# Third feed-forward stage: ScalarE rounds the odd units of the up part, GpSimd the even ones

## Chip, cores and metric

The program runs on 1 core of one Trainium2 chip. The time is the device time of one execution in microseconds (us), and the kernel before is given by the median of three runs. The engines are TensorE (PE), VectorE (DVE), ScalarE (ACT), GpSimd (POOL) and SyncE (SP), which issues the DMAs.

## What is computed

The reference applies four blocks to `x` of 4 x 1024 tokens and 256 columns: an attention over a context of 77 tokens, a feed-forward block, a second attention and a mixture of 8 experts. The change lies in the feed-forward block, which quantises its activations on a grid of 16 bits whose step follows from the largest magnitude of the whole tensor:

```
def act_qdq(x):
    qmax = 2.0 ** (ACT_BITS - 1) - 1.0
    scale = jnp.maximum(jnp.max(jnp.abs(x)) / qmax, 1e-12)
    return jnp.clip(jnp.round(x / scale), -qmax - 1.0, qmax) * scale
x = act_qdq(x)
up = act_qdq(x @ lpbq_dequant(w_up).T)
gate = act_qdq(x @ lpbq_dequant(w_gate).T)
sig = fixed_qdq_u16(jax.nn.sigmoid(gate))
gate = act_qdq(gate * sig)
o = act_qdq(gate * up)
return o @ lpbq_dequant(w_down).T
```

Each `act_qdq` needs the maximum of a whole tensor before any of its elements can be rounded, so the block falls into stages that end with a maximum over everything.

## The kernel before

The function `ffn` (from L1488) works on the 768 x 4096 hidden values as 24 units of 128 x 1024 numbers. It has four stages, each a block of instruction lists, one per engine, that meet at the end of the block.

* **Stage 1** makes the gate part and keeps it on the chip in `G`, 24 units side by side.
* **Stage 2** makes the up part on TensorE, writes its units to memory (`up_scratch`), applies the sigmoid to the gate units, and finds the maxima of the up part and of the gated part. At its end SP starts the loads of the first four up units into the four buffers `f_ul` (`ul` in the code).
* **Stage 3**, where the change is, multiplies the two parts. For each unit u: ScalarE turns the gate unit into integers, `ints(u)` (L1889, from `G` to one of two buffers `f_gq`). GpSimd rounds the up unit in place, `rounded(u)` (L1970): times the factor `kup`, plus the constant ROUND = 12582912, which leaves a number whose low bits are the rounded integer. VectorE does `product(u)` (L1989): subtracts ROUND from the up unit, multiplies with `f_gq`, and writes into `G`; right after it, it takes the largest magnitude of the unit before, `largest(u - 1)` (L1996).
* **Stage 4** rounds the products and multiplies with the down matrix.

Stage 3 carries a second job in the same instruction lists: `Prepare1` (`p1`) folds the key and value matrices of the second attention, in 8 steps m of 2 heads. For each m TensorE makes a key product (L553) and a value product (L563); VectorE multiplies each by the mask (L624, L631); GpSimd adds the null key and the null value (L638, L643); TensorE multiplies with the query and output matrices (`folded_key` L577, `folded_value` L588), transposing pieces of the query matrix on the way (L541); ScalarE copies the results out of PSUM (`key_out` L609, `query_out` L598, `value_out` L618), and SP stores them to memory (L501, L506).

The order on each engine is written out by hand. One step m of ScalarE takes three units:

```
for m in range(NM):
    p1.key_out(act, m, 0)
    p1.key_out(act, m, 1)
    if 3 * m + 2 < NU:
        ints(3 * m + 2)
    if m >= 1:
        p1.value_out(act, m - 1, 0)
    p1.key_out(act, m, 2)
    if 3 * m + 3 < NU:
        ints(3 * m + 3)
    ...
```

then `key_out(m, 3)`, `value_out(m - 1, 1)` and `ints(3m + 4)`; `query_out` for the next step is inside the last two `key_out`. After the last step come `value_out` of step 7, twice. VectorE's step is product(3m), mask of the values, product(3m + 1), mask of the next keys, product(3m + 2). GpSimd's step is rounded(3m + 2), null value, rounded(3m + 3), null key of the next step, rounded(3m + 4), so it runs up to some units ahead of the products. TensorE's step is value product, next key product, folded_key 0 and 1, folded_value 0 of the step before, folded_key 2 and 3, folded_value 1 of the step before; each folded_value waits for the `value_out` before it, which frees its PSUM banks. SP waits in one queue: the load of unit u waits for product(u - 4), which frees its buffer, and the stores of p1 stand between the loads. `ints(u)` from u = 2 on waits for product(u - 2), since there are two buffers `f_gq`.

At the end of stage 3 TensorE waits for the last `value_out`, and then spreads the maximum of the products (L1625, L1635), from which VectorE works out the factor of stage 4.

Of the kernel before, what the change touches and what calls it, by code (L numbers as in the profile page):

```python
# [12 lines left out]
ACT = mybir.ActivationFunctionType  # L13
# [3 lines left out]
P = 128  # L17
# [1470 lines left out]
def ffn(nc, sem, retired, sbuf, xs, c):  # L1488
# [12 lines left out]
    NU, UW = 24, 1024  # L1501
# [4 lines left out]
    ROUND = 12582912.0  # L1506

    def s(n):
        return sem("f_" + n)
# [3 lines left out]
    s_hs, s_b = [s("hs0"), s("hs1")], [s("b0"), s("b1")]  # L1513
    s_um, s_ue, s_ua, s_uw = s("um"), s("ue"), s("ua"), [s("uw0"), s("uw1")]
    s_gq, s_sg, s_cap, s_su, s_g2, s_am2 = s("gq"), s("sg"), s("cap"), s("su"), s("g2"), s("am2")
    s_ul, s_uq, s_g3, s_pr, s_am3 = [s(f"ul{i}") for i in range(4)], s("uq"), s("g3"), s("pr"), s("am3")
    s_oq, s_oh, s_ol, s_dn, s_x2 = s("oq"), s("oh"), s("ol"), s("dn"), s("x2")

    uscr = nc.dram_tensor("up_scratch", (NU, P, UW), F32, kind="Internal").ap()
# [1 line left out]
    with ExitStack() as st:  # L1521
        wTh, wTl, dTh, dTl = c["wTh"], c["wTl"], c["dTh"], c["dTl"]
        sc = sbuf(st, "sc", [P, 24])
        loc = sbuf(st, "loc", [P, 5])
        gmax = sbuf(st, "gmax", [P, 5])
        amt = sbuf(st, "amt", [P, NCH * MF])
# [2 lines left out]
        am3 = sbuf(st, "am3", [P, NU])  # L1529
# [42 lines left out]
        ul = [r3(f"f_ul{i}", [P, UW]) for i in range(4)]  # L1572
# [6 lines left out]
        def unit(n):  # L1579
            return G[:, bass.ds(n * UW, UW)]  # L1580
# [11 lines left out]
        def load(sp, t):  # L1592
            sp.dma_start(ul[t.t0 % 4][:], uscr[bass.ds(t.n, 1)].rearrange("u p n -> p (u n)")
                         ).then_inc(s_ul[t.t0 % 4], 16)
# [13 lines left out]
        def link(dve, instruction):  # L1608

            instruction.then_inc(s_sc, 1)  # L1610
            links[0] += 1
            dve.wait_ge(s_sc, links[0])
# [25 lines left out]
        with nc.Block() as block:  # L1638
            @block.sync
            def _(sp):  # L1640
                retired.clear(sp)

                def store(t):
                    for i, (h_, ready) in enumerate(((hh, s_hh), (hl, s_hl))):
                        sp.wait_ge(ready, t.of(lambda n: 2 * n + 2))
                        sp.dma_start(hscr[bass.ds(t.n * 2 + i, 1)].rearrange("u p n -> p (u n)"),
                                     h_[t.p][:].rearrange("p k n -> p (k n)").bitcast(F32)).then_inc(s_hs[t.p], 16)
                pipeline(sp, store, 0, NCH - 1, 2, 5)
                for i in range(2):
                    load_h(sp, At(i))  # L1650
                for i in range(2):
                    sp.wait_ge(s_hs[i], 32 * NCH // 2)
# [229 lines left out]
        with nc.Block() as block:  # L1882
            NM = p1.NM
            @block.scalar
            def _(act):
                def ints(u):
                    if u >= 2:
                        act.wait_ge(s_pr, u - 1)
                    act.activation(gq[u % 2][:], unit(u), ACT.Copy, scale=ksl).then_inc(s_g3, 1)  # L1889

                ints(0)
                ints(1)
                p1.key_scale(act)
                for k in range(KT):
                    act.wait_ge(p1.s_T, k + 1)
                    p1.query_out(act, 0, k)
# [10 lines that stand above are left out]
                    p1.key_out(act, m, 3)  # L1907
                    if m >= 1:
                        p1.value_out(act, m - 1, 1)
                    if 3 * m + 4 < NU:  # L1910
                        ints(3 * m + 4)
                p1.value_out(act, NM - 1, 0)
                p1.value_out(act, NM - 1, 1)

            @block.sync
            def _(sp):
                def more(u):
                    if u < NU:
                        sp.wait_ge(s_pr, u - 3)
                        load(sp, At(u))  # L1920
                for m in range(NM):
                    more(3 * m + 4)
                    if m >= 2:
                        p1.store_values(sp, m - 2, 1)
                        p1.load_out(sp, m)
                    more(3 * m + 5)
                    if m >= 1:
                        p1.store_keys(sp, m - 1)
                    if m + 2 < NM:
                        p1.load_values(sp, m + 2)  # L1930
                    if m % 2 == 1 and m < NM - 3:
                        p1.load_keys(sp, m // 2 + 2)
                    more(3 * m + 6)
                    if m >= 1:
                        p1.store_values(sp, m - 1, 0)
                p1.store_keys(sp, NM - 1)
                p1.store_values(sp, NM - 2, 1)
                p1.store_values(sp, NM - 1, 0)
                p1.store_values(sp, NM - 1, 1)

            @block.tensor
            def _(pe):
                p1.query_T(pe, 0, 0)
                p1.query_T(pe, 0, 1)
                p1.key_product(pe, 0)
                for m in range(NM):
                    p1.value_product(pe, m)
                    if m + 1 < NM:
                        p1.key_product(pe, m + 1)
                    p1.folded_key(pe, m, 0)  # L1950
                    p1.folded_key(pe, m, 1)
                    if m >= 1:
                        p1.folded_value(pe, m - 1, 0)
                    p1.folded_key(pe, m, 2)
                    p1.folded_key(pe, m, 3)
                    if m >= 1:
                        p1.folded_value(pe, m - 1, 1)
                p1.folded_value(pe, NM - 1, 0)
                p1.folded_value(pe, NM - 1, 1)
                pe.wait_ge(p1.s_We, 4 * NM)  # L1960
                rows_max(pe, 4)
                spread_max(pe, 4)

            @block.gpsimd
            def _(pool):
                def rounded(u):
                    if u < NU:
                        v = ul[u % 4][:]
                        pool.wait_ge(s_ul[u % 4], 16 * (u // 4 + 1))
                        pool.tensor_scalar(v, v, kup, ROUND, ALU.mult, ALU.add).then_inc(s_uq, 1)  # L1970

                p1.constants(pool)
                rounded(0)
                rounded(1)
                p1.null_key(pool, 0)
                for m in range(NM):
                    rounded(3 * m + 2)
                    p1.null_value(pool, m)
                    rounded(3 * m + 3)
                    if m + 1 < NM:  # L1980
                        p1.null_key(pool, m + 1)
                    rounded(3 * m + 4)

            @block.vector
            def _(dve):
                def product(u):
                    dve.wait_ge(s_g3, u + 1)
                    dve.wait_ge(s_uq, u + 1)
                    dve.scalar_tensor_tensor(unit(u), ul[u % 4][:], ROUND, gq[u % 2][:], ALU.subtract,  # L1989
                                             ALU.mult).then_inc(s_pr, 1)  # L1990
                    if u >= 1:
                        largest(u - 1)

                def largest(u):
                    dve.wait_ge(s_pr, u + 1)
                    dve.tensor_reduce(am3[:, u:u + 1], unit(u), AX.X, ALU.max,  # L1996
                                      apply_absolute_value=True).then_inc(s_am3, 1)

                product(0)
                p1.masks(dve)  # L2000
                p1.mask_key(dve, 0)
                for m in range(NM):
                    if m >= 1:
                        product(3 * m)
                    p1.mask_value(dve, m)
                    product(3 * m + 1)
                    if m + 1 < NM:
                        p1.mask_key(dve, m + 1)
                    product(3 * m + 2)
                largest(NU - 1)  # L2010
                dve.wait_ge(s_am3, NU)
                dve.tensor_reduce(loc[:, 4:5], am3[:], AX.X, ALU.max).then_inc(s_loc, 1)
                fold_max(dve, 4)
                link(dve, dve.tensor_tensor(sps, ssl, sup, ALU.mult))
                integer_scale(dve, 4, sps, 1.0, spr, kpr)
# [372 lines left out]
```

## Time and profile before

| | us |
|---|---|
| median of three runs | 1203.74 |
| lowest and highest run | 1201.26 and 1206.43 |
| the profiled execution, its own time | 1201.73 |
| its span, from the first to the last instruction | 1200.0 |
| stage 3 in it, from the block's start to the first rounding of stage 4 | 481.6 to 566.9 |

The profile is one execution. Times in it are us from the start of the span. A row of the grouped view gives busy time and the mean of one instruction in ns, and then the idle time of the engine just before, with what ended it. In the timeline a row is one instruction, or several alike that follow one another ("x2"), with its start and its duration; successive instructions of one engine overlap slightly, so that start to start is shorter than a duration.

### The profile page before, as it was taken

Reading aid. Unit: us, or ns where it says so; the run is one execution under the profiler, and the core shown is the slowest. Engines: PE = TensorE matmul, PEld = TensorE weight load, DVE = VectorE, ACT = ScalarE, POOL = GpSimd, SP = SyncE. Lnnn points to the kernel's source line nnn. Section 1 sums busy time; section 2 is a strip of 40 time slices with the busy share of each in tenths; the row PEclk is TensorE's granted clock in tenths of the full one; section 3 lists DMA queues with packets and bytes.
Section 4 is the critical chain, followed back from the end, with each engine's and each line's share of the span. In section 5 each row is a group of like instructions: output and inputs, shape, how many; then the busy total and the mean of one; then the engine's idle time right before and its main releaser. Section 6 shows DMA issues by size and latency. Waiting matters only on the chain. (4 is left out here: it accounts for less than half of the span.)

```text
span 1200.0 us, 19905 instructions
## 1 busy us (share of the span) xinstructions
PE 1092.3 (91%) x6208; PEld 902.4 (75%) x6208; DVE 954.8 (80%) x2563; ACT 602.0 (50%) x1337; POOL 473.6 (39%) x546
## 2 busy tenths in 40 slices
PE   7899999996898885895997899999999969999997
PEld 5677777885786664442996898889989858888786
DVE  4688998886685989897664888988888759888886
ACT  1566766773555887586781333433433323333332
POOL 1245445432000757674000444555554434343433
PEclk9899999998899998687898999999999979999999
DMA  9000000000233686597204011011000000000000
GB/s 275 1 2 1 1 1 1 1 2 1 106 119 127 220 291 245 162 350 266 88 1 144 21 44 45 1 45 45 1 1 1 1 1 19 18 17 17 26 18 26
DMA packets 50048, 82.56 MB, mean 69 GB/s; under 512 B 4636, under 2 KB 35696, under 8 KB 49968
## 3 DMA queue, kind: packets, MB, share of 16 engines
q1 hardware_dynamic: 48591, 80.77, 19.9%
q10 hardware_dynamic: 1376, 0.79, 0.3%
q8 instruction: 42, 0.69, 0.2%
q14 instruction: 39, 0.31, 0.1%
HBM read 45.65 MB, written 35.90 MB: 68 GB/s over the span
## 5 line engine op out<-in xcount | busy, mean ns | idle before, releaser
L1134 PE MATMUL a_ps<-VW,a_PT 128*128 128x256 f32 x640 | 143.5, 379 | 0.0
L1134 PEld LDWEIGHTS a_ps<-VW,a_PT 128*128 128x128 f32 x640 | 120.2, 190 | 15.0
L1172 ACT ACTIVATE a_U<-a_U 128x1280 f32<-128x1280 f32 x32 | 40.7, 1271 | 110.7 <-DVE a_U L1257 110.7
L2245 POOL TENSOR_TENSOR m_half<-m_half 128x512 f32<-128x512 f32 x32 | 41.2, 1286 | 130.6 <-ACT m_half L2207 130.6
L1151 ACT COPY a_PT<-a_ps 128x512 f32<-128x512 f32 (+1 forms) x96 | 46.0, 517 | 82.6 <-PE a_ps L1097 82.6
L2147 PE MATMUL m_ps<-m_wh,m_xh 128*128 128x512 f32 x256 | 86.6, 420 | 0.0
L915 DVE TENSOR_SCALAR a_U<-a_ps 128x320 f32<-128x320 f32 x128 | 59.2, 484 | 32.8 <-PE a_ps L723 21.5
L1850 POOL TENSOR_SCALAR f_sg<-f_sg 128x1024 f32<-128x1024 f32 x24 | 36.7, 1529 | 113.6 <-ACT f_sg L1807 113.2
L2147 PE MATMUL m_ps<-m_wl,m_xh 128*128 128x512 f32 x256 | 80.9, 398 | 0.0
L1249 DVE TENSOR_REDUCE a_mx<-a_ps 128x4 f32<-128x320 f32 x128 | 62.4, 488 | 22.8 <-PE a_ps L1084 22.4
L2147 PE MATMUL m_ps<-m_wh,m_xl 128*128 128x512 f32 x256 | 80.6, 396 | 0.0
L1199 POOL TENSOR_TENSOR a_U<-a_U,a_rc 128x1280 f32<-128x1280 f32 x32 | 74.6, 2331 | 12.9 <-DVE a_rc L1236 12.9
L806 PEld LDWEIGHTS a_ps<-vals,a_PT 128*128 128x128 f32 x640 | 76.4, 192 | 2.0 <-issue 0.4
L1084 PE MATMUL a_ps<-k_high,a_xnT 128*128 128x320 f32 x256 | 67.8, 347 | 8.6 <-DVE a_U L1257 4.6
L806 PE MATMUL a_ps<-vals,a_PT 128*128 128x34 f32 (+1 forms) x640 | 74.2, 273 | 0.0
L2279 DVE SCALAR_TENSOR_TENSOR xs<-m_ps,m_g,xs 128x256 f32 (+1 forms) x128 | 61.4, 480 | 13.1 <-PE m_ps L2147 10.6
L2214 ACT ACTIVATE m_ex<-m_ls 128x8 f32<-128x8 f32 x32 | 6.7, 209 | 128.2 <-DVE m_ls L2300 128.2
L1192 POOL TENSOR_TENSOR a_xrs<-a_xve,mhalf 128x1 f32<-128x1 f32 x32 | 18.1, 564 | 132.6 <-DVE a_xve L1305 128.9
L865 ACT ACTIVATE a_U<-a_U,a_mx 128x80 f32<-128x80 f32 x256 | 67.6, 346 | 0.0
L878 POOL TENSOR_TENSOR a_xrs<-a_xve,mhalf 128x1 f32<-128x1 f32 x32 | 21.4, 669 | 114.1 <-DVE a_xve L989 114.1
L886 POOL TENSOR_TENSOR a_U<-a_U,a_mx 128x320 f32<-128x320 f32 x64 | 45.8, 718 | 44.8 <-DVE a_mx L920 44.4
L1257 DVE TENSOR_TENSOR a_U<-a_ps,a_mx 128x320 f32<-128x320 f32 x128 | 59.6, 487 | 2.2
(257 smaller groups left out, 3179.6 us busy)
## 6 DMA issues: line engine op xcount, KB each, us to landing
up_scratch<-f_ub SPq DMA_DIRECT2D x24, 512.0 KB, 3.0
f_ul<-up_scratch SPq DMA_DIRECT2D x24, 512.0 KB, 5.5
key_scratch<-p_keys SPq DMA_DIRECT2D x8, 640.0 KB, 6.7
vw_scratch<-p_vw SPq DMA_DIRECT2D x16, 320.0 KB, 5.7
k_raw<-key_scratch SPq DMA_DIRECT2D x8, 640.0 KB, 6.1
VW<-vw_scratch SPq DMA_DIRECT2D x4, 1280.0 KB, 5.7
xs<-in_x SPq DMA_DIRECT2D x4, 1024.0 KB, 12.4
h_scratch<-f_hh SPq DMA_DIRECT2D x8, 512.0 KB, 2.7
```

Source lines behind the costliest of these rows:

```text
L806: last = pe.matmul(PV[:, h0 * E0:(h0 + nh) * E0], PTs[t.p][:, j, :], pr.vals[:].rearrange("p b s e -> p (b s e)")[:, bass.ds(t.batch * (NS ...
L865: last = act.activation(v, v, ACT.Exp, bias=mx[nxt.p][:, h:h + 1])
L886: pool.tensor_tensor(v, v, mx[a.p][:, 4 * g:4 * g + 4].unsqueeze(2).broadcast_to([P, 4, KP]), ALU.add).then_inc(s_sh, 1)
L915: dve.tensor_scalar(U[a.p][:, g * QW:(g + 1) * QW], S[sb[g]][:, 0:QW], CLAMP, -CLAMP, ALU.min, ALU.max).then_inc(s_clip, 1)
L1084: last = pe.matmul(S[sb[g]][:, 0:QW], x_[a.p][:, k, :], k_[a.batch % 2][:, k, g * QW:(g + 1) * QW], start=(n == 0), stop=(n == 3 * KT - 1))
L1134: last = pe.matmul(Y[:, 0:D], PTs[t.p][:, j, :], fold.values[t.batch % 2][:, j, :], start=(j == 0), stop=(j == NJ - 1))
L1151: act.copy(PTs[t.p][:, js[0]:js[-1] + 1, :].rearrange("p j n -> p (j n)"), R[k][:, 0:len(js) * P]).then_inc(s_PTe, 1)
L1199: pool.tensor_tensor(heads(U[a.p]), heads(U[a.p]), rc[a.p][:].unsqueeze(2).broadcast_to([P, H, KP]), ALU.mult).then_inc(s_N, 1)
L1249: dve.tensor_reduce(mx[a.p][:, 4 * g:4 * g + 4], quad(g), AX.X, ALU.max).then_inc(s_mx, 1)
L1257: dve.tensor_tensor(U[a.p][:, g * QW:(g + 1) * QW].rearrange("p (h k) -> p h k", k=KP), quad(g), mx[a.p][:, 4 * g:4 * g + 4].unsqueeze(2). ...
L2147: last = pe.matmul(o_, x_[a.p][:, k, :], w_[:, k, cols], start=(n == 0), stop=(n == 3 * KT - 1))
L2279: dve.scalar_tensor_tensor(xt(t), X[e // 2][:, (e % 2) * D:(e % 2 + 1) * D], g[t.p][:, e:e + 1], xt(t), ALU.mult, ALU.add).then_inc(s_acc, 1)
```

## The change

GpSimd keeps the rounding of the even units. The odd units are rounded on ScalarE, right behind `ints(u)` of the same unit, by an ACTIVATE of the function Identity with `kup` as its scale and the constant ROUND as its bias. The bias has to be a column in SBUF (`rc`), which GpSimd fills by a memset ahead of its other work in the stage. The one semaphore of the rounding becomes one for even and one for odd units, and a third one says that the column is filled. Nothing else moves.

```diff
-    s_ul, s_uq, s_g3, s_pr, s_am3 = [s(f"ul{i}") for i in range(4)], s("uq"), s("g3"), s("pr"), s("am3")
+    s_ul, s_g3, s_pr, s_am3 = [s(f"ul{i}") for i in range(4)], s("g3"), s("pr"), s("am3")
+    s_uq_even, s_uq_odd, s_rc = s("uq_even"), s("uq_odd"), s("rc")
...
+        rc = sbuf(st, "round", [P, 1])
...
                     act.activation(gq[u % 2][:], unit(u), ACT.Copy, scale=ksl).then_inc(s_g3, 1)
+                    if u % 2 == 1:
+                        v = ul[u % 4][:]
+                        if u == 1:
+                            act.wait_ge(s_rc, 1)
+                        act.wait_ge(s_ul[u % 4], 16 * (u // 4 + 1))
+                        act.activation(v, v, ACT.Identity, bias=rc[:, 0:1], scale=kup).then_inc(s_uq_odd, 1)
...
                 def rounded(u):
-                    if u < NU:
+                    if u < NU and u % 2 == 0:
                         v = ul[u % 4][:]
                         pool.wait_ge(s_ul[u % 4], 16 * (u // 4 + 1))
-                        pool.tensor_scalar(v, v, kup, ROUND, ALU.mult, ALU.add).then_inc(s_uq, 1)
-
+                        pool.tensor_scalar(v, v, kup, ROUND, ALU.mult, ALU.add).then_inc(s_uq_even, 1)
+
+                pool.memset(rc[:], ROUND).then_inc(s_rc, 1)
                 p1.constants(pool)
...
                     dve.wait_ge(s_g3, u + 1)
-                    dve.wait_ge(s_uq, u + 1)
+                    dve.wait_ge(s_uq_odd if u % 2 else s_uq_even, u // 2 + 1)
```

## Rows read from the trace of the kernel before

**Rows 1.** Stretches: busy PE, PEld, DVE, ACT, POOL (x instructions); PEclk, DMA share, GB/s.

```profile
481.60:566.90 85.30, 71.49 (x274) 37.60 (x274) 71.82 (x79) 58.26 (x105) 54.63 (x43) 0.78 0.80 273
...
503.80:520.60 16.80, 14.90 (x72) 8.19 (x71) 16.80 (x17) 14.57 (x27) 11.71 (x10) 1.00 1.04 362
520.60:530.60 10.00, 9.91 (x29) 5.11 (x29) 7.71 (x8) 6.20 (x13) 7.76 (x7) 0.50 1.03 370
530.60:548.60 18.00, 15.69 (x74) 8.49 (x73) 17.93 (x17) 15.47 (x30) 12.46 (x10) 0.97 0.97 336
548.60:554.20 5.60, 5.51 (x16) 2.80 (x18) 5.51 (x6) 4.25 (x9) 3.92 (x4) 0.50 0.98 349
```

**Rows 2.** Who waited for whom in stage 3: us in total, times, longest.

```profile
ACT p_keys L609 <- PE f_ps L577: 17.6, 6, 6.6
...
PE f_ps L588 <- ACT p_vw L618: 8.3, 7, 2.2
```

**Rows 3.** Timeline of DVE, products 0, 7, 8, 9, 11, 14; the last maximum.

```profile
484.14 2.06 DVE L1989 SCALAR_TENSOR_TENSOR G<-f_ul,f_gq 128x1024 f32<-128x1024 f32 x1 [2.52 <-POOL f_ul L1970]
...
508.66 1.21 DVE L1989 SCALAR_TENSOR_TENSOR G<-f_ul,f_gq 128x1024 f32<-128x1024 f32 x1
...
511.32 1.44 DVE L1989 SCALAR_TENSOR_TENSOR G<-f_ul,f_gq 128x1024 f32<-128x1024 f32 x1
...
513.84 1.81 DVE L1989 SCALAR_TENSOR_TENSOR G<-f_ul,f_gq 128x1024 f32<-128x1024 f32 x1
...
519.76 1.44 DVE L1989 SCALAR_TENSOR_TENSOR G<-f_ul,f_gq 128x1024 f32<-128x1024 f32 x1
...
530.67 2.04 DVE L1989 SCALAR_TENSOR_TENSOR G<-f_ul,f_gq 128x1024 f32<-128x1024 f32 x1 [2.36 <-ACT f_gq L1889]
...
560.05 0.18 DVE L2012 TENSOR_REDUCE loc<-am 128x1 f32<-128x24 f32 x1
```

**Rows 4.** Timeline of POOL: the rounding beside product 11.

```profile
519.01 1.11 POOL L1970 TENSOR_SCALAR f_ul<-f_ul,sc 128x1024 f32<-128x1024 f32 x1
```

**Rows 5.** Timeline of ACT: ints(9) and what follows it, key_out of step 3, the last copies.

```profile
512.65 1.16 ACT L1889 ACTIVATE f_gq<-G,sc 128x1024 int16<-128x1024 f32 x1
513.69 0.27 ACT L598 COPY p_wqT<-f_ps 128x128 f32<-128x128 f32 x1
...
517.21 0.95 ACT L609 ACTIVATE p_keys<-f_ps,p_gsc 128x320 f32<-128x320 f32 x2 [0.82 <-DMA key_scratch<-p_keys]
...
563.24 1.07 ACT L618 COPY p_vw<-f_ps 80x512 f32<-80x512 f32 x2 [1.19 <-PE f_ps L588]
```

**Rows 6.** Groups of instructions, 470 to 572 us: busy, mean ns, idle before.

```profile
L1989 DVE SCALAR_TENSOR_TENSOR G<-f_ul,f_gq 128x1024 f32<-128x1024 f32 x24 | 36.2, 1510 | 8.0 <-ACT f_gq L1889 5.4 <-POOL f_ul L1970 2.5
...
L1889 ACT ACTIVATE f_gq<-G,sc 128x1024 int16<-128x1024 f32 x24 | 27.6, 1153 | 10.3 <-PEq L1779 10.3
...
L598 ACT COPY p_wqT<-f_ps 128x128 f32<-128x128 f32 x16 | 4.2, 266 | 0.2 <-PE f_ps L577 0.2
...
L519 POOL MEMSET p_nve<- 128x4 f32 x1 | 0.1, 106 | 0.1
```

**Rows 7.** Groups of ACT over the whole execution: an Identity with a bias, a table load.

```profile
L856 ACT ACTIVATE a_qT<-a_ps,bq 128x128 f32<-128x128 f32 x64 | 20.0, 364 | 19.7 <-PE a_ps L783 19.7
...
L1775 ACT ACT_TABLE_LOAD x1 | 1.3, 1283 | 0.0
```

**Rows 8.** DMA issues of the page: KB each, us to landing.

```profile
f_ul<-up_scratch SPq DMA_DIRECT2D x24, 512.0 KB, 5.5
```

**Rows 9.** Timeline of PE: folded_value 1 in steps 3, 5, 6 and 7.

```profile
520.69 2.00 PE L588 MATMUL f_ps<-p_wo,p_VT 64*80 64x256 f32 x8 [1.43 <-ACT p_vw L618]
...
539.43 1.09 PE L588 MATMUL f_ps<-p_wo,p_VT 64*80 64x256 f32 x8 [0.17 <-ACT p_vw L618]
...
548.69 2.00 PE L588 MATMUL f_ps<-p_wo,p_VT 64*80 64x256 f32 x8 [2.23 <-ACT p_vw L618]
...
557.50 1.09 PE L588 MATMUL f_ps<-p_wo,p_VT 64*80 64x256 f32 x8 [1.51 <-ACT p_vw L618]
```

## The prediction

> **What bounds the kernel now.** I read the busy time by stretches first, for stage 3 and for its parts that differ in TensorE's granted clock. The stage takes 85.3 us of the span of 1200.0, with ScalarE busy for 58.26 and VectorE for 71.82 [rows 1]. What the change can win or lose is inside those 85 us, and the average hides two regimes. In the stretches from 503.8 to 520.6 and from 530.6 to 548.6 the granted clock is 1.00 and 0.97, so TensorE runs at 2.4 GHz, and VectorE is busy for 16.80 of 16.80 and 17.93 of 18.00 us [rows 1]: VectorE sets the pace there. In the two stretches at a clock of 0.50 (1.2 GHz), 10.0 and 5.6 us long, TensorE is the busy one (9.91 of 10.00 and 5.51 of 5.60), and VectorE is idle for 2.3 us of the first [rows 1].
>
> The timeline of VectorE gives the pace of a step, which is three units: product 8 begins at 511.32 and product 11 at 519.76, 8.44 us later; product 14 follows only 10.91 us after that, in the stretch at half clock [rows 3].
>
> The same timeline shows why VectorE is slow where it is the bound. Product 11 takes 1.44 us while GpSimd's rounding that began at 519.01 ran until 520.12 [rows 3, 4]; product 7, at whose start no GpSimd instruction was under way, takes 1.21 us [rows 3], and the mean over the 24 is 1.510 us [rows 6]. A product that begins during a rounding waits for its end. That is the cost at which the change aims: at most 24 x (1.51 - 1.21) = 7.2 us in all.
>
> Third, the waits: ScalarE waits for TensorE for 17.6 us in 6 pieces (start and half-clock stretches), TensorE for ScalarE's copies (L618) for 8.3 us in 7 pieces, and VectorE for ScalarE's integers for 5.4 us [rows 2, 6]. So ScalarE, idle by its average, is already on the path. And the stage does not end with VectorE: its last maximum starts at 560.05, while ScalarE's last copies start at 563.24 and run until 564.31 [rows 3, 5], and TensorE waits for them before it goes on to the maximum.
>
> **The price of a rounding on ScalarE.** No ACTIVATE of this shape with a scale and a bias that are both columns is in the trace. The nearest is `ints`, 128 x 1024 with a column as scale: 1.153 us [rows 6], and 1.04 us from its start to the next start (512.65 to 513.69) [rows 5]. An Identity with a bias column, 128 x 128 out of PSUM, takes 364 ns, where a plain copy of that size out of PSUM takes 266 [rows 7, 6], so a column costs up to 0.10 us. The bounds are 1.04 and 1.14 us of ScalarE's time; I take 1.14, since the new instruction has one column more than `ints`. Twelve are 13.7 us.
>
> **Part by part, against the profiled execution (1201.73 us, of which 1200.0 are span; 2.0 below the median of 1203.74).**
>
> *Off GpSimd.* Twelve roundings leave and their 12 chances to hold up a product. At most that is the 7.2 us above, and about half if what stays (12 roundings, 16 additions) goes on delaying. It pays only where VectorE sets the pace, and only if nothing else takes over.
>
> *Start.* Product 0 takes 2.06 us [rows 3], because the rounding of unit 1 runs beside it. That one moves, so product 0 ends 2.06 - 1.21 = 0.85 earlier, and with it the masks and TensorE's first key product, which waits for them. The new memset (a column; a memset of four columns takes 0.106 us [rows 6]) comes ahead of it: 0.1 late. Net -0.75, and this is on the path, since TensorE starts there.
>
> *Middle, at full clock.* From 503.8 to 520.6 ScalarE is busy for 14.57 of 16.80 us [rows 1], or 7.32 in a step of 8.44. A step has one odd unit or two, in turn, so 1.5 x 1.14 = 1.71 us come on top: 9.03 us, 0.59 above the pace of VectorE. ScalarE becomes the bound by a little, however fast VectorE gets. Bounds: nothing, if the busy time overlaps more than the rows show and the pace stays; all of 1.71 a step, if ScalarE's waits stay as they are beside it. One such wait is for a DMA (0.82 us at 517.21 [rows 5]) whose start hangs on products, and it shrinks when ScalarE is late. I take 0.59. The stretches at full clock are 16.8 + 18.0 = 34.8 us [rows 1], 4.1 steps: +2.4.
>
> *Order inside a unit.* The rounding stands behind `ints(u)`, so an odd product now waits for both: its two inputs come from one engine one after the other. `ints(9)` ends at 513.81 and product 9 starts at 513.84 [rows 5, 3], so there is no slack there, and that product would start about 1.1 us late. This is the way in which the 0.59 a step reaches VectorE, no cost beside it.
>
> *At half clock and before 503.8.* ScalarE waits for TensorE there (17.6 us [rows 2]); some 4 roundings lie in that wait. I cost them at nothing. If the stretches at half clock vanished, they would cost 1.14 each.
>
> *The loads.* ScalarE now waits in its queue for the up unit, with copies that TensorE needs behind it. The load of unit u starts when product(u - 4) ends and lands 5.5 us later [rows 8]; for u = 13 product 9 ends at 515.65, so that is 521.2. But `ints(13)` needs product 11, which ends at 521.20 [rows 3], and the rounding follows 1.04 after. The unit is there by about a microsecond: no cost.
>
> *The end.* The last odd unit, 23, is rounded ahead of the copy (L618) for which TensorE waits 1.51 us at 557.50 [rows 9]. Nothing hides that: +1.14. What VectorE gains at the end is lost, since it is ready 4 us before ScalarE. The semaphores and the new column's place in SBUF I cost at nothing: no row has a term for them.
>
> Sum: -0.75 + 2.4 + 1.14 = +2.8. That gives 1204.5 for an execution like the profiled one and 1203.74 + 2.8 = **1206.5** for the median. A change of 0.5% is 6.0 us, about what a measurement of this kernel can tell from none.
>
> **The rivals.**
>
> *The contention was the price, and ScalarE has room (less time).* On the average of the stage ScalarE is idle for 27 us [rows 1], twice the 13.7. If its work fits into its waits, half of the 7.2 us shows: -3.6, and with the start's 0.75 among it about 1200.1. Against it: the idle time lies at the start and at half clock, not where VectorE is full. To pass -6.0 the stretches at half clock, which cost 10.91 - 8.44 = 2.5 us in the first, would have to go as well.
>
> *TensorE's clock (slower).* TensorE waited 1.43 us for the copy in step 3 and 2.23 us in step 6, and each time the matmuls behind the wait took 2.00 us in place of 1.09; after a wait of 0.17 us in step 5 and after 1.51 us in step 7 they stayed at 1.09 [rows 9]. In steps 5 and 7 a rounding (units 17 and 23) now stands ahead of that copy, and the waits become some 1.3 and 2.65 us. If the clock then falls in both, step 5 costs 2.5 more, and the three last folded_value 0.91 each: 2.8 + 2.5 + 2.7 = +8.0, or 1211.7. With step 5 alone it is +5.3, still within 0.5%. What decides is whether a wait near 1.4 us is enough; the rows show it both ways.
>
> *Table loads (slower).* If Identity needed another table than the functions around it, 24 loads of 1.283 us [rows 7] would come: +30.8, at 1234. Against it: the 64 Identities of the first attention [rows 7] stand between exponentials, and the whole trace has three loads. The Trainium skill ("ScalarE: Activation LUTs", Table sets) puts copy and identity into every set, and by its section What ACT_TABLE_LOAD costs a switch takes about 2.66 us with its drain, so 24 would be some 64 us; by the first sentence there is none. The trace agrees with that one.
>
> *It does not do what it says.* That GpSimd goes on rounding all units is excluded by the code; that the products are no shorter, because the even roundings and the null additions now meet them more often, is possible, and leaves the sum as it is, as VectorE is not the bound then.
>
> **How the numbers follow.** The forecast, ScalarE slightly over the pace, has 0.56: by its bounds for the middle and the price, from -0.75 + 0 + 1.04 = +0.3 to -0.75 + 4.1 x 1.71 + 1.14 = +7.4, so 1204.0 to 1211.1, mostly below +5. The gain has 0.18, and 0.04 of it beyond 6.0 us. The clock has 0.23, of which 0.17 is over 6.0 us; table loads 0.02, and the last rival's 0.01 lies with the forecast's time. The forecast's own part over 6.0 us is 0.05. Slower by over 0.5%: 0.17 + 0.02 + 0.05 = 0.24; faster 0.04; same 0.72. The range goes from 1201.0, which keeps most of the gain's upper half, to 1212.0, which holds the clock's case; the tables and the better half of the gain are left out.
>
> **What the profile would show.** Right: products with a mean near 1.35 us; the ACTIVATE on `f_ul` twelve times at 1.15 to 1.25 us; ScalarE busy for some 72 us in the stage and nearly all of a step at full clock; VectorE waiting longer for ScalarE than the 5.4 us, odd products above all; a step of about 9 us; the stage some 88 us long. The prediction is wrong if VectorE stays full at full clock (the gain), if the granted clock has a third stretch at 0.50 (the clock), or if the waits of ScalarE for a load show.

## The result and the profile after

The change makes the kernel slower by half a per cent: 1211.51 us against 1205.67 for the kernel before (medians of 12 runs each), a ratio of 1.005 with a 95% interval of 1.003 to 1.007, or +3.6 to +8.4 us. The forecast was +2.8, with a range that reached +8.3. The direction and the range held; the size was too small by half, and the ratio lies on the bound of 0.5% between the case given 0.72 and the one given 0.24. The measured time is 0.5 us from the upper end of the range, 1212.0, in part because the median of before is now 1205.67 and not 1203.74, and the +5.8 us lies in the clock rival's +5.3 to +8.0 as well. Four more runs of the same kernel gave a ratio of 1.008, which on 1203.74 would be 1213, beyond the range: that the range held owes something to luck.

The profiled execution of the change took 1214.11 us, 12.4 above that of before, but 5.5 of these are there when the first matmul of stage 1 starts (310.6 against 305.1 us), in code that the change doesn't touch, and another 2.3 come about in stages 1 and 2. So I compare stage 3 alone, from the first `ints` to the first rounding of stage 4: 84.9 us before, **91.0 after**. A step is measured on ScalarE from its first `key_out` (L609) to that of the next step.

The busy time by stretches of the change: the whole stage, steps 3, 4, 5 and 6, and what follows the first `key_out` of step 7. Columns as in [rows 1].

```profile
489.60:580.90 91.30, 71.60 (x274) 36.45 (x274) 68.27 (x78) 70.92 (x118) 36.14 (x32) 0.78 0.79 255
...
526.68:535.94 9.26, 7.03 (x35) 3.75 (x34) 8.04 (x8) 9.26 (x16) 5.80 (x5) 1.00 1.04 372
535.94:547.24 11.30, 9.16 (x28) 4.72 (x29) 9.50 (x10) 8.38 (x15) 4.82 (x4) 0.70 1.01 358
547.24:556.50 9.26, 7.97 (x43) 4.19 (x39) 6.83 (x7) 9.26 (x16) 3.16 (x4) 1.00 0.89 300
556.50:565.24 8.74, 7.62 (x34) 3.86 (x33) 8.55 (x9) 8.29 (x16) 3.73 (x3) 0.80 0.93 286
565.24:580.80 15.56, 6.26 (x30) 2.60 (x26) 7.64 (x15) 8.08 (x14) 1.77 (x1) 0.66 0.60 192
```

ScalarE was busy for 58.26 us of the stage [rows 1] and is now for 70.92. In steps 3 and 5, which have two rounded units, it is busy for 9.26 of 9.26 us, at full clock, while VectorE is idle for 1.2 and 2.4 us: the bound has moved from VectorE to ScalarE. The mean granted clock of the stage is 0.78 as before. In a longer stage that is more time at half clock: by twice the missing share some 40 us of 91.3, where before it was some 38 of 85.3 (estimates from the two rows). So this row doesn't tell whether the clock had a part; the experiments on TensorE's clock do.

The groups of instructions of the change that answer to [rows 6], with the new one (L1897) and GpSimd's rounding (L1978):

```profile
L1998 DVE SCALAR_TENSOR_TENSOR G<-f_ul,f_gq 128x1024 f32<-128x1024 f32 x24 | 32.3, 1346 | 15.7 <-ACT f_ul L1897 10.5 <-POOL f_ul L1978 2.6 <-ACT f_gq L1891 2.3
...
L1891 ACT ACTIVATE f_gq<-G,sc 128x1024 int16<-128x1024 f32 x24 | 28.0, 1170 | 10.3 <-PEq L1781 10.3
...
L1978 POOL TENSOR_SCALAR f_ul<-f_ul,sc 128x1024 f32<-128x1024 f32 x12 | 15.6, 1296 | 8.0 <-DMA f_ul<-up_scratch 8.0
...
L1897 ACT ACTIVATE f_ul<-f_ul,round,sc 128x1024 f32<-128x1024 f32 x12 | 15.0, 1250 | 0.0
```

The products fell from a mean of 1.510 to 1.346 us, 3.9 us in all. VectorE's idle time before them rose from 8.0 to 15.7 us, most of it for ScalarE's rounding (10.5). One wait took the place of the other, and the new one is larger. The waits, as in [rows 2]:

```profile
PE f_ps L588 <- ACT p_vw L618: 15.4, 10, 3.7
...
ACT p_keys L609 <- PE f_ps L577: 10.9, 3, 5.8
...
DVE G L1998 <- ACT f_ul L1897: 10.5, 10, 2.4
```

ScalarE waits less for TensorE (17.6 to 10.9), and TensorE waits more for ScalarE (8.3 to 15.4). ScalarE's timeline in step 3 shows the queue: `key_out`, `ints(11)`, the rounding of unit 11 and behind it the copy for which TensorE waits; at the end the rounding of unit 13, and the next step at once.

```profile
526.68 0.94 ACT L609 ACTIVATE p_keys<-f_ps,p_gsc 128x320 f32<-128x320 f32 x2 [0.30 <-DMA key_scratch<-p_keys]
527.51 1.15 ACT L1891 ACTIVATE f_gq<-G,sc 128x1024 int16<-128x1024 f32 x1
528.55 1.23 ACT L1897 ACTIVATE f_ul<-f_ul,round,sc 128x1024 f32<-128x1024 f32 x1
529.69 1.05 ACT L618 COPY p_vw<-f_ps 80x512 f32<-80x512 f32 x2
...
534.80 1.26 ACT L1897 ACTIVATE f_ul<-f_ul,round,sc 128x1024 f32<-128x1024 f32 x1
535.94 0.95 ACT L609 ACTIVATE p_keys<-f_ps,p_gsc 128x320 f32<-128x320 f32 x2
```

From the start of a rounding to the next start it is 1.14 us (528.55 to 529.69, 534.80 to 535.94), and product 11 begins at 529.89, after a wait of 0.58 us for it. TensorE at the stage's start and end:

```profile
495.47 2.50 PE L553 MATMUL f_ps<-p_ctxT,p_wk 96*128 96x320 f32 x4 [0.68 <-DVE p_k L624]
...
569.35 1.22 PE L588 MATMUL f_ps<-p_wo,p_VT 64*80 64x256 f32 x8 [3.69 <-ACT p_vw L618]
571.81 2.00 PE L588 MATMUL f_ps<-p_wo,p_VT 64*80 64x256 f32 x8 [1.25 <-ACT p_vw L618]
574.96 2.00 PE L588 MATMUL f_ps<-p_wo,p_VT 64*80 64x256 f32 x8 [1.15 <-ACT p_vw L618]
```

Before, the first key product of step 1 and the last two folded_value were:

```profile
488.56 1.39 PE L553 MATMUL f_ps<-p_ctxT,p_wk 96*128 96x320 f32 x4 [1.79 <-DVE p_k L624]
...
559.85 1.09 PE L588 MATMUL f_ps<-p_wo,p_VT 64*80 64x256 f32 x8 [1.26 <-ACT p_vw L618]
562.10 1.09 PE L588 MATMUL f_ps<-p_wo,p_VT 64*80 64x256 f32 x8 [1.16 <-ACT p_vw L618]
```

The last three folded_value took 1.22, 2.00 and 2.00 us, where the profile of before had 1.09 for the first of them [rows 9] and for the two others: 1.95 us more, the last two at half clock.

### The profile page after: what moved, and what is told of

Its sections match the earlier page's. It is cut to its first block and busy times, and to the rows that moved or that the text cites. A ratio compares the mean times of both kernels' runs of the same rounds, so it can differ in the third digit from the quotient of the medians.

```text
span 1212.4 us, 19907 instructions
## 1 busy us (share of the span) xinstructions
PE 1096.9 (90%) x6208; PEld 904.4 (75%) x6208; DVE 950.7 (78%) x2563; ACT 614.7 (51%) x1349; POOL 454.7 (38%) x535
## 5 line engine op out<-in xcount | busy, mean ns | idle before, releaser
L806 PEld LDWEIGHTS a_ps<-vals,a_PT 128*128 128x128 f32 x640 | 79.8, 199 | 2.2 <-issue 0.4
L1249 DVE TENSOR_REDUCE a_mx<-a_ps 128x4 f32<-128x320 f32 x128 | 62.3, 487 | 22.3 <-PE a_ps L1084 22.0
L806 PE MATMUL a_ps<-vals,a_PT 128*128 128x34 f32 (+1 forms) x640 | 77.5, 279 | 0.0
L2288 DVE SCALAR_TENSOR_TENSOR xs<-m_ps,m_g,xs 128x256 f32 (+1 forms) x128 | 61.3, 479 | 13.1 <-PE m_ps L2156 10.6
L1257 DVE TENSOR_TENSOR a_U<-a_ps,a_mx 128x320 f32<-128x320 f32 x128 | 59.6, 486 | 2.2
```

The source lines that it names most:

```text
L806: last = pe.matmul(PV[:, h0 * E0:(h0 + nh) * E0], PTs[t.p][:, j, :], pr.vals[:].rearrange("p b s e -> p (b s e)")[:, bass.ds(t.batch * (NS ...
L1249: dve.tensor_reduce(mx[a.p][:, 4 * g:4 * g + 4], quad(g), AX.X, ALU.max).then_inc(s_mx, 1)
L1257: dve.tensor_tensor(U[a.p][:, g * QW:(g + 1) * QW].rearrange("p (h k) -> p h k", k=KP), quad(g), mx[a.p][:, 4 * g:4 * g + 4].unsqueeze(2). ...
L2288: dve.scalar_tensor_tensor(xt(t), X[e // 2][:, (e % 2) * D:(e % 2 + 1) * D], g[t.p][:, e:e + 1], xt(t), ALU.mult, ALU.add).then_inc(s_acc, 1)
```

## The experiments

In the order of the table, each is one kernel; the stage is from its one profile, the ratio from its runs against those of before. "Steps" is from the first `key_out` of step 0 to that of step 7, "end" from there to stage 4; what is left of the stage is its start.

| kernel | stage 3, us | steps | end | ratio, 95% interval |
|---|---|---|---|---|
| before | 84.9 | 63.2 | 12.5 | |
| before, second profile | 86.7 | 63.6 | 14.4 | 1.0006, 0.9987 to 1.0026 |
| the change | 91.0 | 65.9 | 15.6 | 1.005, 1.003 to 1.007 |
| the change, second profile | 91.1 | 65.1 | 16.4 | 1.008, 1.0057 to 1.0102 |
| odd units not rounded | 81.6 | 59.6 | 14.3 | 0.9998, 0.9979 to 1.0017 |
| odd integers made twice | 91.5 | 65.2 | 16.4 | 1.0037, 1.0018 to 1.0057 |
| unit 23 back on GpSimd | 90.1 | 66.1 | 14.4 | 1.0024, 1.0004 to 1.0044 |
| 5, 11, 17, 23 back | 88.2 | 64.3 | 14.4 | 1.0022, 1.0004 to 1.0040 |
| column in `sc` | 91.5 | 66.1 | 15.9 | 1.0032, 1.0008 to 1.0055 |
| last unit of each step | 86.1 | 64.9 | 13.5 | 1.0019, 0.9999 to 1.0039 |
| unit 1 alone | 86.3 | 61.9 | 14.8 | 0.9991, 0.9974 to 1.0009 |
| the change, TensorE filled | 88.6 | 63.5 | 15.5 | 1.0033, 1.0008 to 1.0057 |
| unit 1 alone, filled | 83.5 | 62.3 | 13.5 | 0.9979, 0.9963 to 0.9994 |
| before, filled | 84.2 | 63.1 | 12.4 | 0.9975, 0.9954 to 0.9995 |

The two profiles of before differ by 1.8 us: 0.5 less at the start, 0.4 more in the steps and 1.9 more at the end. So a difference of 1 us between two single profiles shows nothing.

**The relief without the price.** Of the change, the rounding on ScalarE is left out as well:

```diff
-                    if u % 2 == 1:
...
-                        act.activation(v, v, ACT.Identity, bias=rc[:, 0:1], scale=kup).then_inc(s_uq_odd, 1)
...
-                    dve.wait_ge(s_uq_odd if u % 2 else s_uq_even, u // 2 + 1)
+                    if u % 2 == 0:
+                        dve.wait_ge(s_uq_even, u // 2 + 1)
+                    else:
+                        dve.wait_ge(s_ul[u % 4], 16 * (u // 4 + 1))
```

> The odd units are not rounded at all (their products use the unit as it was loaded), so GpSimd loses twelve roundings and ScalarE gains nothing: the relief of the change without its price. The stage, from the first ints to the first rounding of stage 4, took 84.9 us before and 91.0 after. Theory (ScalarE's twelve roundings and their place in its queue are the whole loss): the stage gets shorter than before, by 1 to 4 us (0.75 at the start, and up to half of the 7 us of waiting for GpSimd), total -1 to -4 us. Rival (the relief is worth nothing because ScalarE and the DMA set the pace beside VectorE): the stage stays within 0.5 us of 84.9. Rival (something else of the change, the new column's place or the memset, costs time): the stage stays above 86.

Its whole stage by the view of stretches, and its products by groups:

```profile
485.20:567.10 81.90, 66.97 (x274) 34.94 (x274) 68.14 (x78) 58.13 (x106) 41.34 (x32) 0.81 0.81 285
```

```profile
L1995 DVE SCALAR_TENSOR_TENSOR G<-f_ul,f_gq 128x1024 f32<-128x1024 f32 x24 | 32.6, 1356 | 6.2 <-ACT f_gq L1891 3.5 <-POOL f_ul L1972 2.6
```

81.6 us, so in its one profile the stage is 3.3 to 5.1 us shorter than in the two of before when ScalarE has nothing to pay for it, and by this the price on ScalarE is the difference to 91.0, some 9.4 (an estimate). The runs don't show the gain: by the interval of the ratio the whole program is 2.5 us faster at the most. In the profiled execution stages 1 and 2 took 79.7 and 100.6 us against 79.2 and 97.8, which takes back as much as stage 3 gained. That the whole program gains from the relief is not shown.

**The price without the relief.** The kernel before, with one more ACTIVATE for each odd unit:

```diff
+                    if u % 2 == 1:
+                        act.activation(gq[u % 2][:], unit(u), ACT.Copy, scale=ksl).then_inc(s_dup, 1)
+                        act.wait_ge(s_dup, u // 2 + 1)
                     act.activation(gq[u % 2][:], unit(u), ACT.Copy, scale=ksl).then_inc(s_g3, 1)
```

> The kernel before, with GpSimd rounding every unit, but ScalarE makes the integers of each odd unit twice, one after the other, with the same result: the price on ScalarE without the relief. One more ACTIVATE of 1.15 us where the change has one of 1.25. Theory (ScalarE's added time in its queue is the loss): the stage takes 90 to 94 us against 84.9, total +5 to +9 us, as much as the change or a little more, since VectorE keeps waiting for GpSimd. Rival (the loss of the change comes from the rounding itself having left GpSimd, or from layout): 85 to 87 us.

91.5 us in the stage and 1.0037 by the runs (+4.5 us, just under the +5 expected): twelve more ACTIVATEs on ScalarE make a loss like the change's without a rounding being moved and without a new column. Its products:

```profile
L1993 DVE SCALAR_TENSOR_TENSOR G<-f_ul,f_gq 128x1024 f32<-128x1024 f32 x24 | 32.2, 1343 | 15.3 <-ACT f_gq L1893 12.7 <-POOL f_ul L1974 2.5
```

Here GpSimd still rounds all 24 units, and yet the products take 1.343 us on average, as short as in the change. So the shorter products of the change don't prove the relief. The likely reason is that VectorE, where it waits for ScalarE, starts later and meets fewer of GpSimd's instructions; the rows don't show this product by product.

**Place in the queue.** Units 23, or 5, 11, 17 and 23, stay on GpSimd:

```diff
-                    if u % 2 == 1:
+                    if u in ON_ACT:
...
-                    if u < NU and u % 2 == 0:
+                    if u < NU and u not in ON_ACT:
```

> The change with unit 23 left on GpSimd, so that no rounding stands ahead of the copies at the end of the stage. Theory (a rounding there costs its own 1.14 us, nothing hides it): the stretch from the last copy of key_out 0 (step 7) to stage 4 shrinks by 1.1 us against the change; total -1.1. Rival (TensorE's clock: the longer wait lets the clock fall for the last three folded_value, which took 1.22, 2.00 and 2.00 us against 1.09): the last folded_value are back at 1.09 and the end shrinks by 3 us or more.

The end takes 14.4 us in place of 15.6: the 1.2 us that a rounding there costs by itself. The last two folded_value stay at 2.00 us, so the rival's 3 us are not there: the half clock at the end comes without this rounding too.

> The change with units 5, 11, 17 and 23 left on GpSimd: those whose rounding on ScalarE stands directly ahead of the copy (value_out 0) for which TensorE waits. Eight units stay on ScalarE. Theory (place in the queue decides): these four cost more than a third of the loss: stage 85.5 to 88 us against 91.0 with all twelve. Rival (only the number counts, 12 x the same price): stage 91.0 - 4 x 0.5 = 89 us. Rival (clock): TensorE's waits for the copies sum to under 10 us as against 15.4, and fewer stretches at half clock show.

88.2 us: 2.8 of the 6.1 us go with a third of the roundings, a little less than expected. Of these, 1.2 are again the end's, from unit 23; the other three gave 1.6 in the steps, 0.5 each, which is the flat price of the rival. TensorE's waits for the copies fell to 9.8 us, as the clock rival said, but the granted clock of the stage fell too, to 0.73, so the gain is not the clock's. ScalarE's `key_out` at the starts of steps 1 to 4:

```profile
503.67 0.95 ACT L609 ACTIVATE p_keys<-f_ps,p_gsc 128x320 f32<-128x320 f32 x2 [3.11 <-PE f_ps L577]
511.80 0.97 ACT L609 ACTIVATE p_keys<-f_ps,p_gsc 128x320 f32<-128x320 f32 x2
520.67 0.95 ACT L609 ACTIVATE p_keys<-f_ps,p_gsc 128x320 f32<-128x320 f32 x2 [0.57 <-PE f_ps L577]
529.21 0.96 ACT L609 ACTIVATE p_keys<-f_ps,p_gsc 128x320 f32<-128x320 f32 x2
```

With one rounding left in them, steps 1 and 3 are 8.13 and 8.54 us long, not 9.26: step 1, in which ScalarE is busy throughout, lost 1.13 us by it, what a rounding takes. Where ScalarE has no wait, the number of roundings sets the length of a step. Step 4, with one rounding and a granted clock of 0.63, is 12.4 us long.

**Layout.** `rc` is a free column of `sc`, so nothing behind it moves: `rc = sc[:, 13:14]`.

> The change with the constant's column put into a free column of the small tensor sc, so that every tensor stands where it stood before; instructions and order are those of the change. Theory (ScalarE's queue is the loss, the layout is nothing): the same as the change, stage 3 at 90 to 92 us, ratio 1.004 to 1.006. Rival (the new column moves all that lies behind it in SBUF, and this costs in the stages before and in stage 3): stages 1 and 2 back at 79.2 and 97.8 us and the total 2 us or more under the change's.

Stage 3 is as in the change (91.5). Stages 1 and 2 took 79.3 and 97.0 us, against 79.6 and 99.7 in the change, as the rival said. The ratio, 1.0032, is inside the change's interval of 1.003 to 1.007, at its lower end, 2 us under the change's; the runs don't part the two. So the layout is out as a cause of the loss in stage 3, but a part of the whole program's loss, by these two ratios some 2 us, may be the column's, by way of the stages before. Over all kernels of the table stage 2 took 97.0 to 100.6 us with the column ahead of the other tensors and 97.0 to 99.0 without; these ranges overlap and show no difference. For stage 1 see the last section.

**The end of the step.** ScalarE rounds units 1, 4, 7, ... 22 (the diff is that above, with `ON_ACT` these eight).

> ScalarE rounds unit 1 and, in each step, the last unit 3m + 4 alone (4, 7, ... 22; eight units in all), whose rounding stands ahead of the first key_out of the next step, where ScalarE has to wait anyway for TensorE or a DMA; the column is in sc. Theory (place in the queue): it fits into the waits, the stage takes 82.5 to 85 us against 84.9 before, total -2 to 0. Rival (each rounding costs the same wherever it stands, 6.1 / 12 = 0.5 us): stage 88 to 89 us, total +3 to +4.

86.1 us and a ratio of 1.0019: the number of neither side. Eight roundings at the ends of the steps cost less than eight twelfths of the change's 6.1 us. The expected 82.5 to 85 us didn't come; whether the roundings are free there is open, since the stage lies between the two profiles of before (84.9 and 86.7) and the interval of the ratio holds 1.

> ScalarE rounds unit 1 alone; the column is in sc. Theory (product 0 no longer meets a rounding, and TensorE starts by that much earlier): the first key product of step 1 starts 0.7 to 0.8 us earlier after the stage's start than the 6.4 us before, and the stage takes 84.2 us, total -0.75, which the runs can't tell from nothing. Rival (the stage's length is set by where TensorE's clock falls, not by its start): the stage anywhere between 83 and 87.

The first key product of step 1 starts 5.62 us after the stage's start, 0.8 sooner than in before (6.43), as in the change. The runs show nothing (0.9991), and the stage no gain either (86.3 us, within the rival's 83 to 87): in this profile, as in the change, those matmuls ran at half clock and took 2.50 us where before they took 1.39.

**TensorE's clock.** Six transposes of the identity are added to each step ahead of folded_value 1, in the change:

```diff
                     if m >= 1:
+                        pe.wait_ge(p1.s_vm, m + 1)
+                        for _ in range(6):
+                            pe.transpose(p1.VB[:, 0:P], p1.ident[:], p1.ident[:])
                         p1.folded_value(pe, m - 1, 1)
```

> The change with six more transposes of the identity on TensorE in each step from step 1 on, ahead of folded_value 1, where TensorE waits for ScalarE's copy; their results are written into a bank that the next product overwrites. They take some 1.3 us of the wait at full clock, 2.5 at half. Rival (TensorE's clock falls in these waits, and that is a part of the loss): no stretch at half clock after the start, stage 86 to 89 us against 91.0. Theory (ScalarE's queue sets the pace either way): stage 90 to 92 us, the waits of TensorE for the copies shrink from 15.4 to under 8 us and nothing else changes.

The stage's row, to be read against 0.78 for the change:

```profile
481.70:570.50 88.80, 73.40 (x316) 39.31 (x316) 66.06 (x78) 70.87 (x117) 36.37 (x32) 0.83 0.79 263
```

The granted clock rises to 0.83 and the stage takes 88.6 us, 2.4 less; steps 1, 3 and 5 are 9.3 us as in the change. The change's stage took 91.0, 91.1 and, with the column in `sc`, 91.5 us, so the clock very likely had a part beside the queue. The rival's "no stretch at half clock after the start" did not come true: the end is at half clock here too. The ratio, 1.0033, is not told apart from the change's. The waits for the copies stayed at 10.6 us, above the 8 expected.

> The kernel before once more, for a second profile of stage 3: one execution shows 84.9 us, with the three last folded_value at full clock and 12.5 us from the first key_out of step 7 to the end of the stage. Theory (the clock falls at other places from execution to execution; the first profile of before had a lucky end): stage 84 to 88 us, the end 14 to 15 us with folded_value at 2.00 us. Rival (the waits of before are too short to let the clock fall at the end, and the change's are not): the end again at 12.5 us.

The end of before in the second profile:

```profile
558.12 1.09 PE L588 MATMUL f_ps<-p_wo,p_VT 64*80 64x256 f32 x8 [3.96 <-ACT p_vw L618]
560.47 2.00 PE L588 MATMUL f_ps<-p_wo,p_VT 64*80 64x256 f32 x8 [1.26 <-ACT p_vw L618]
563.62 2.00 PE L588 MATMUL f_ps<-p_wo,p_VT 64*80 64x256 f32 x8 [1.15 <-ACT p_vw L618]
```

The same kernel, and its last two folded_value run at half clock: the profile on which the prediction rests had the better end of the two, by 1.9 us.

> The change once more, for a second profile of stage 3. Theory (ScalarE's time sets the length of a step): the steps with two rounded units (1, 3, 5) are again 9.3 us long from key_out to key_out, those with one and at full clock 8.5 to 8.9, and the stage takes 89 to 92 us. Rival (clock alone): the 9.3 us steps go when the clock falls elsewhere.

The stage takes 91.1 us, as in the first profile. Where its steps begin:

```profile
505.29 0.94 ACT L609 ACTIVATE p_keys<-f_ps,p_gsc 128x320 f32<-128x320 f32 x2 [3.12 <-PE f_ps L577]
515.26 0.95 ACT L609 ACTIVATE p_keys<-f_ps,p_gsc 128x320 f32<-128x320 f32 x2 [0.58 <-PE f_ps L577]
523.38 0.96 ACT L609 ACTIVATE p_keys<-f_ps,p_gsc 128x320 f32<-128x320 f32 x2
...
542.80 0.97 ACT L609 ACTIVATE p_keys<-f_ps,p_gsc 128x320 f32<-128x320 f32 x2
552.79 0.94 ACT L609 ACTIVATE p_keys<-f_ps,p_gsc 128x320 f32<-128x320 f32 x2 [0.58 <-PE f_ps L577]
560.92 0.96 ACT L609 ACTIVATE p_keys<-f_ps,p_gsc 128x320 f32<-128x320 f32 x2
```

Steps 1 and 5 are 10.0 us and steps 2 and 6 8.1, not 9.3 and 8.6 as expected; but a pair is 18.1 us, where in the first profile steps 5 and 6 made 18.0. ScalarE is busy for 17.5 to 17.6 us of such a pair in both profiles, so it is close to setting the pace there. Step 3 took 11.3 us this time, with a mean clock of 0.70, as step 4 did in the first profile: the half clock fell elsewhere and the 9.3 us steps went, as the rival said, but the loss stayed.

**A version that beats both.** The fill in every step and twice at the end, once with unit 1 on ScalarE and once with all units on GpSimd:

> Unit 1 alone on ScalarE, all others on GpSimd, the column in sc; and six more transposes of the identity on TensorE ahead of folded_value 1 in every step from 1 on and ahead of both folded_value at the end, so that TensorE's waits for the copies are mostly filled. Theory (with ScalarE free, what is left of the loss beside VectorE's pace is the half clock in the stage): fewer us at half clock than 27, stage 80 to 84 us, total -1 to -4 against before. Rival (the fill itself makes the copies late, and VectorE sets the pace anyway): stage 85 to 88.

> The kernel before, with GpSimd rounding every unit, and the fill alone: six more transposes on TensorE in each step and twice at the end. Unit 1 on ScalarE and the fill together gave a ratio of 0.9979 and a stage of 83.5 us. Theory (the fill does it, by the clock; unit 1 gives 0.8 us at the start): stage 83.5 to 85.5 us, total -1 to -3 us. Rival (unit 1 is needed for it): stage 85 to 88 us, total within 1 us of before.

The stages' rows, first with unit 1, then without:

```profile
482.40:566.20 83.80, 70.61 (x328) 38.99 (x328) 70.78 (x78) 59.65 (x106) 57.10 (x43) 0.91 0.81 278
```

```profile
482.00:567.00 85.00, 73.36 (x328) 40.39 (x328) 72.49 (x81) 57.99 (x105) 56.00 (x43) 0.86 0.80 275
```

Granted clock 0.91 and 0.86, ratios 0.9979 and 0.9975, both intervals under 1, if only just: about 2.5 to 3 us faster than before. Unit 1 isn't needed for it. By twice the missing share of the clock (an estimate) some 15 and 24 us of these stages were at half clock, and some 38 and 37 in the two profiles of before; the expectation's 27 counts only the first 58 us of a stage. The stage of the second is 0.7 and 2.5 us shorter than in those two; that the whole gain comes by the clock is likely, since nothing else was added, but one profile doesn't show it.

## Why the prediction was right in direction and too small

- **The price of a rounding.** Forecast 1.14 us of ScalarE's time; measured 1.14 from start to start, 1.250 us long. Right. By the Trainium skill ("ScalarE: Activation LUTs", What ACT_TABLE_LOAD costs) a second pointer operand adds about 93 ns; the trace agrees, 1.250 against 1.153 us for `ints` before.
- **The middle.** Forecast 9.03 us a step on average, +2.4 in all; measured (9.26 + 8.74) / 2 = 9.0 in steps 5 and 6, and the stretch over the seven steps went from 63.2 to 65.9, +2.7. The sum is right for the first profiles; between the second ones it is +1.5. Step by step it can't be read off: steps 5 and 6 took 18.1 us before too, with half clock in step 6. The two experiments that part price from relief show the mechanism: it is ScalarE's time.
- **Order inside a unit.** VectorE's new wait for the rounding, 10.5 us in 10 pieces, is where the queue reaches it. Right.
- **The loads.** No wait of ScalarE for a load shows; right. No table load came: the new instruction has no idle time before it.
- **The start.** Forecast -0.75 "on the path, since TensorE starts there". The products of step 1 do start 0.8 us sooner, but the first `key_out` came 9.5 us after the stage's start against 9.2: the matmuls between ran at half clock. This step failed: what TensorE gained in start it lost in clock. Ten profiles have unit 1 off GpSimd. In seven the granted clock was 0.50 or 0.51 from 5 to 17 us after the stage's start, and the first `key_out` came at 9.5 us; in three (odd units not rounded, last unit of each step, unit 1 alone filled) it was 1.00, and `key_out` came at 7.7. The four profiles in which GpSimd rounds unit 1 have 0.58 to 0.63 there and 8.7 to 9.9 us. So the start decides less than the clock does.
- **The end.** Forecast +1.14, measured +3.1 (12.5 to 15.6). The rounding's own part is right: 1.2 us, by leaving unit 23 on GpSimd. The other 1.9 us are the last folded_value at half clock, which I had priced as a rival. That this is the change's doing is not shown: the kernel before has it in its second profile. The term was measured against a favourable end; between the second profiles it is +2.0 (14.4 to 16.4).
- **The sum.** +0.3 + 2.7 + 3.1 = 6.1 against -0.75 + 2.4 + 1.14. Against before's second profile it is 91.0 - 86.7 = 4.3. The mis-sized terms are the two that took TensorE's clock as it stood in one execution. The new column's place, put at nothing, goes with 0.4 us in stage 1 and perhaps more in stage 2.
- **The rivals.** The gain: the relief shows in one profile of stage 3 (81.6 us without the price), not in the runs, and is smaller than the price. The clock rival's +5.3 to +8.0 holds the measured time, but its mechanism, longer waits in steps 5 and 7 behind a rounding, came only in part: step 5 stayed at 1.00 and step 4 had the half clock, and the end had it with unit 23 on ScalarE and without.
- **The signs.** The products (1.346 us), the new ACTIVATE (1.250), ScalarE's busy time (70.92 us) and the step of 9 us came as forecast; the stage of 91 us is 3 longer than the 88. One sign of being wrong came as well, the third stretch at 0.50: after the stage's start the change's profile has 539.5 to 546.2, 560.1 to 563.2 and 570.3 to the end. It doesn't part the theory from the rival, as the end of before's second profile is at half clock too.

What stays open: why the whole program did not get faster where stage 3 did with the odd units unrounded, and how much of the change's loss the new column made in the stages before.

## What to carry to other kernels

Before work goes to an engine that is idle on average, its busy time is to be read in the stretch where the work will run, and its queue for who waits behind the new instruction: ScalarE, idle for 27 us of the stage, had 1.1 us to spare in a step and was asked for 1.7. A wait that a neighbour causes (a product behind a rounding) can vanish by itself when its engine waits for something else, so a shorter instruction in the new profile is no proof of a gain. And a term that hangs on TensorE's granted clock needs more than one profile, since the places where the clock falls differed between two profiles of one kernel, before and after alike.

## What I had not expected

Work that computes nothing made the kernel faster: with 54 transposes in TensorE's waits the stage's granted clock was 0.86, where the two profiles of before have 0.78 and 0.79, and the ratio came to 0.9975 (0.9954 to 0.9995). And the four bytes of the new column seem to have a price of their own: stage 1 (from its first matmul to the first integers of stage 2), whose instructions are unchanged, takes 79.59 to 79.85 us in the six profiles of kernels that allocate it ahead of the stages' tensors, and 79.16 to 79.35 in the eight of those that don't; the cause wasn't looked for. Whether the bias needs a column at all was not tried.
